# Cross attention scores over 32 partitions per head, with the rows placed by three strided transfers

### What does this kernel compute?

```python
x = x + self_attention(layernorm(x))            # 16 heads of 16 features, 128 queries x 128 keys
x = x + cross_attention(layernorm(x), ctx)      # 16 heads of 8 tokens, 256 queries x 256 keys
x = x + experts(layernorm(x))                   # top 6 of 32 experts, and 2 shared, relu squared

def cross_attention(query, key, value):         # each 128 x 256, transposed first
    q, k, v = heads(query.T @ Wq.T + bq), heads(key.T @ Wk.T + bk), heads(value.T @ Wv.T + bv)
    p = softmax(q @ k.T / sqrt(128))            # 16 x 256 x 256 per batch
    return (join(p @ v) @ Wo.T + bo).T
```

### Which lines change?

Each head's cross rows get 32 partitions of their own in a new tile `XQK`, queries and keys side by side: of every four partitions three hold hi x hi, hi x lo and lo x hi of one feature, and of the fourth ones two hold the parts of the maxima against ones. A score matmul contracts over its head's 32 partitions (`n % 4`) in place of 128. `x1c` keeps its two matmuls of 256 columns per head; `x2c` goes by heads as well, with two matmuls of 256 columns in place of one of 512. The rows are placed by three strided transfers per batch, each for queries and keys at once; the rows of the maxima are cleared by one small transfer before a tile's next use. The two parts of the cross rows come from two ScalarE and two VectorE instructions straight from PSUM; GpSimd's subtraction goes. In both attentions the maxima are doubled by a small VectorE copy, so that one transposition and one transfer bring both parts. The rows of self attention take 9 transfers in place of 13, and its first scores contract over 96 partitions. The split of the expert stage's input into parts moves from ScalarE and VectorE, between the stages, to GpSimd, per batch. The orders of all engines are new.

```diff
     "PE": """
-    pv 2 @3, pv 3 @3, x1c 7 @4, x1c 8 @4, x2c 14 @5, norm @3, x1c 9 @4, xpv 2 @5, attnT @3, x1c 10 @4, x2c 15 @5,
-    x1c 11 @4, wo @3, x1c 12 @4, x1c 13 @4, x3T @6, xpv 3 @5, x1c 14 @4, x1c 15 @4, xqk @3, xnorm 0 @5, p1 0 @2,
-    xmT @4, xnorm 1 @5, p1 1 @2, xattnT @5, p1 2 @2, y @5, x2c 0 @4, p1 3 @2, x2c 1 @4, logits @6, xT @1, x2c 2 @4,
-    x2c 3 @4, mT @2, v @1, x2c 4 @4, x2c 5 @4, xpv 0 @4, x2c 6 @4, x2c 7 @4, qk 0 @1, qk 1 @1, x2c 8 @4, x2c 9 @4,
-    qk 2 @1, qk 3 @1, x2c 10 @4, x2c 11 @4, xpv 1 @4, x2c 12 @4, x1c 0 @3, x1c 1 @3, x2c 13 @4, xv @3, x1c 2 @3,
-    p2 0 @2, x1c 3 @3, p2 1 @2, x1c 4 @3, p2 2 @2, x1c 5 @3, gT @6, p2 3 @2, x1c 6 @3, pv 0 @2, pv 1 @2
+    p1 2 @2, xattnT @5, logits @6, p1 3 @2, y @5, xT @1, x2c 0 @4, x2c 1 @4, x1c 0 @3, mT @2, x2c 2 @4, x1c 1 @3,
+    x2c 3 @4, x1c 2 @3, x2c 4 @4, x1c 3 @3, x2c 5 @4, x1c 4 @3, x2c 6 @4, x1c 5 @3, x2c 7 @4, xpv 0 @4, xpv 1 @4,
+    x2c 8 @4, x1c 6 @3, x1c 7 @3, qk 0 @1, p2 0 @2, qk 1 @1, qk 2 @1, qk 3 @1, p2 1 @2, p2 2 @2, v @1, p2 3 @2,
+    pv 0 @2, pv 1 @2, pv 2 @2, pv 3 @2, x1c 8 @3, x1c 9 @3, x2c 9 @4, norm @2, x1c 10 @3, x2c 10 @4, x2c 11 @4,
+    x1c 11 @3, attnT @2, x2c 12 @4, x1c 12 @3, x1c 13 @3, x2c 13 @4, wo @2, x1c 14 @3, x1c 15 @3, x2c 14 @4, gT @6,
+    x2c 15 @4, xv @3, xqk @2, xpv 2 @4, xpv 3 @4, xmT @3, p1 0 @1, xnorm 0 @4, p1 1 @1, xnorm 1 @4, x3T @5
...
     "SP": """
-    xq_rows @3, xk_rows @3, max_hi_row @2, max_lo_row @2, xv @3, k_rows @1, q_rows @1, gT @6, xmax_hi_row @3,
-    xmax_lo_row @3
+    gT @6, max @1, q_rows @0, k_rows @0, x_reset @1, x_rows @1, xmax @2, xv @2
...
-        xqk_full = sb("xqk_full", [P, 2, D])
-        xqk_hi = sb("xqk_hi", [P, 2, D])
-        xqk_lo = sb("xqk_lo", [P, 2, D])
-        XQ3 = [sb(f"XQ3_{i}", [P, 4, 4, D]) for i in range(2)]
-        XK3 = [sb(f"XK3_{i}", [P, 4, D]) for i in range(2)]
+
+        xqk_parts = sb("xqk_parts", [P, 4, D])
+
+
+        XQK = [sb(f"XQK{i}", [P, 4, 2, D]) for i in range(2)]
+        zero_rows = sb("zero_rows", [2 * H, D])
         XV1 = [sb(f"XV1_{i}", [P, NX, H, 32]) for i in range(2)]
         xnegmax = sb("xnegmax", [P, NX, H])
-        xmax_hi = sb("xmax_hi", [H, D])
-        xmax_lo = sb("xmax_lo", [H, D])
+        xmax_twice = sb("xmax_twice", [P, NX, 2 * H])
+        xmax_hi = sb("xmax_hi", [2 * H, D])
+        xmax_rows = sb("xmax_rows", [2 * H, D])
...
                     for c, ks in enumerate((qk_hi, qk_lo, qk_hi)):
-                        for odd in range(2):
-                            r = 32 * c + 16 * odd
-                            sp.dma_start(K3[side][r:r + 16, :, :], ks[:, 2 + odd, :]).then_inc(k_placed, 16)
+                        sp.dma_start(K3[side][32 * c:32 * c + 32, :, :], ks[:, 2:4, :]).then_inc(k_placed, 16)
                 elif name == "q_rows":
                     if b < 2:
                         sp.wait_ge(consts_set, b + 1)
                     after(sp, qk_lo_done, b)
                     after(sp, pv_in, b - 2)
-                    sp.dma_start(Q3[side][96:98], Q3[side][98:100]).then_inc(q_placed, 16)
                     for c, qs in enumerate((qk_hi, qk_hi, qk_lo)):
                         for odd in range(2):
                             r = 32 * c + 16 * odd
-                            sp.dma_start(Q3[side][r:r + 16, :, odd, :], qs[:, odd, :]).then_inc(q_placed, 16)
-                elif name == "max_hi_row":
-                    after(sp, max_hi_done, b)
-                    sp.dma_start(Q3[side][96:97], max_hi[:]).then_inc(max_placed, 16)
-                elif name == "max_lo_row":
-                    after(sp, max_lo_done, b)
-                    sp.dma_start(Q3[side][97:98], max_lo[:]).then_inc(max_placed, 16)
-                elif name == "xmax_hi_row":
-                    after(sp, xmax_hi_done, b)
-                    sp.dma_start(XQ3[side][96:97], xmax_hi[:]).then_inc(xmax_placed, 16)
-                elif name == "xmax_lo_row":
-                    after(sp, xmax_lo_done, b)
-                    sp.dma_start(XQ3[side][97:98], xmax_lo[:]).then_inc(xmax_placed, 16)
-                elif name == "xk_rows":
-                    if b < 2:
-                        sp.wait_ge(consts_set, 2)
-                    after(sp, xqk_lo_done, b)
-                    after(sp, xpv_in, b - 2, 4, 3)
-                    for c, ks in enumerate((xqk_hi, xqk_lo, xqk_hi)):
-                        sp.dma_start(XK3[side][32 * c:32 * c + 32, :, :], ks[:, 1, :]).then_inc(xk_placed, 16)
-                elif name == "xq_rows":
+                            sp.dma_start(Q3[side][r:r + 16, :, odd, :],
+                                         qs[64 * odd:64 * odd + 64, 0:2, :]).then_inc(q_placed, 16)
+                elif name == "max":
+                    after(sp, max_rows_done, b)
+                    sp.dma_start(Q3[side][96:98], max_rows[:]).then_inc(max_placed, 16)
+                elif name == "xmax":
+                    after(sp, xmax_rows_done, b)
+                    sp.dma_start(XQK[side][11:P:16, :, 0, :], xmax_rows[:]).then_inc(xmax_placed, 16)
+                elif name == "x_reset" and b >= 2:
+                    after(sp, x2c_in, b - 2, 16, 15)
+                    sp.dma_start(XQK[side][11:P:16, :, 0, :], zero_rows[:]).then_inc(x_reset, 16)
+                elif name == "x_rows":
                     if b < 2:
                         sp.wait_ge(cross_set, b + 1)
-                    after(sp, xqk_lo_done, b)
-                    after(sp, xpv_in, b - 2, 4, 3)
-                    sp.dma_start(XQ3[side][96:98], XQ3[side][98:100]).then_inc(xq_placed, 16)
-                    for c, qs in enumerate((xqk_hi, xqk_hi, xqk_lo)):
-                        for hh in range(4):
-                            r = 32 * c + 8 * hh
-                            sp.dma_start(XQ3[side][r:r + 8, :, hh, :],
-                                         qs[32 * hh:32 * hh + 32, 0, :]).then_inc(xq_placed, 16)
+                    after(sp, x2c_in, b - 2, 16, 15)
+                    after(sp, xqk_hi_done, b, 2, 1)
+                    sp.dma_start(XQK[side][0:P:4], xqk_parts[:, 0:3:2, :]).then_inc(x_placed, 16)
+                    after(sp, xqk_lo_done, b, 2, 1)
+                    sp.dma_start(XQK[side][1:P:4], xqk_parts[:, 0:4:3, :]).then_inc(x_placed, 16)
+                    sp.dma_start(XQK[side][2:P:4], xqk_parts[:, 1:3, :]).then_inc(x_placed, 16)
...
                     nc.gpsimd.tensor_tensor(x_bo[:], xres[:, b, :], bo_sb[:], ALU.add).then_inc(x_bo_done, 1)
-                elif name == "xqk":
-                    after(pool, xqk_hi_done, b)
-                    after(pool, xq_placed, b - 1, 13, 12, 16)
-                    after(pool, xk_placed, b - 1, 3, 2, 16)
-                    nc.gpsimd.tensor_tensor(xqk_lo[:].bitcast(F32R), xqk_full[:], xqk_hi[:],
-                                            ALU.subtract).then_inc(xqk_lo_done, 1)
                 elif name == "x3T":
+                    at = slice(b * T, b * T + T)
                     after(pool, x3T_now_done, b)
-                    nc.gpsimd.tensor_copy(x3T[:, :, bass.ds(b * T, T)], x3T_now[:]).then_inc(x3T_kept, 1)
+                    nc.gpsimd.tensor_copy(x3_hi[:, :, at].bitcast(F32R), x3T_now[:]).then_inc(x3_hi_done, 1)
+                    after(pool, x3_hi_done, b)
+                    nc.gpsimd.tensor_tensor(x3_lo[:, :, at].bitcast(F32R), x3T_now[:], x3_hi[:, :, at],
+                                            ALU.subtract).then_inc(x3_kept, 1)
                 elif name == "root":
...
                 elif name == "x2c":
-                    g, kt, pair = n // 4, n // 2 % 2, n % 2
                     slot = bank_of[name, n, b]
                     after(act, x2c_in, b, 16, n)
                     if n % 4 == 0:
-                        after(act, xpv_in, b - 1, 4, g)
-                    h = 4 * g + 2 * pair
-                    nc.scalar.activation(xprobs[:, kt, h:h + 2, :], exp_ring[slot][:]
-                                         .rearrange("p (h t) -> p h t", h=2), ACT.Exp, scale=XSCALE).then_inc(x2c_done, 1)
+                        after(act, xpv_in, b - 1, 4, n // 4)
+                    nc.scalar.activation(xprobs[:, :, n, :], exp_ring[slot][:].rearrange("p (k t) -> p k t", k=NX),
+                                         ACT.Exp, scale=XSCALE).then_inc(x2c_done, 1)
                 elif name == "pv":
                     after(act, pv_in, b)
...
                 elif name == "xqk":
-                    after(act, xqk_full_done, b)
-                    after(act, xqk_lo_done, b - 1)
-                    after(act, xq_placed, b - 1, 13, 12, 16)
-                    after(act, xk_placed, b - 1, 3, 2, 16)
-                    nc.scalar.copy(xqk_hi[:].bitcast(F32R), xqk_full[:]).then_inc(xqk_hi_done, 1)
+                    after(act, xqk_in, b)
+                    after(act, x_placed, b - 1, 3, 2, 16)
+                    for k in range(2):
```

(170 more changed lines are left out.)

32 lines of the change are left out of this document (9 added, 23 removed).

### What does the profiler show before the change?

One profiled execution on the slowest core, in us unless ns is written; L12 is line 12 of the kernel. 1 busy time (PEld: TensorE's weight loads), 2 busy tenths in 40 slices (PEclk: granted clock), 3 DMA queues, 4 the chain that ended last, 5 costly groups with the idle time before them and its releaser, 6 DMA issues.

```text
span 998.4 us, 18915 instructions
## 1 busy us (share of the span) xinstructions
PE 874.2 (88%) x6141; PEld 701.7 (70%) x6144; DVE 583.5 (58%) x1333; ACT 425.1 (43%) x821; POOL 361.2 (36%) x510
## 2 busy tenths in 40 slices
PE   2467988988889898898898779999999999999997
PEld 1345666666666666666664438887989989999996
DVE  2336557877778776787665535644545555554544
ACT  1012555445554455554554253443444434443442
POOL 4011114234442344423433053364453433434341
PEclk9578999999999999999977799999999999999999
DMA  5122221222211222222212003343443453344432
GB/s 179 33 59 53 66 63 47 59 63 67 63 51 53 62 68 59 53 58 62 68 36 70 10 23 117 127 146 119 140 134 130 150 170 129 130 153 146 139 126 95
DMA packets 73153, 89.21 MB, mean 89 GB/s; under 512 B 10416, under 2 KB 55232, under 8 KB 73024
## 3 DMA queue, kind: packets, MB, share of 16 engines
q1 hardware_dynamic: 73056, 88.37, 29.2%
q0 software_dynamic: 32, 0.02, 0.0%
HBM read 59.23 MB, written 2.38 MB: 62 GB/s over the span
## 4 chain that ended last, share of the span: by engine, by line
PE 74%; DVE 11%; issue 8%; ACT 2%; SPq 2%; DMA 2%; POOL 1%; DVEq 0%; ACTq 0%; POOLq 0%
PE bank L1092 20%; PE bank L1080 18%; PE bank L926 8%; PE bank L1021 5%; PE bank L937 5%; PE bank L950 3%; PE bank L915 2%; PE bank L971 2%; PE bank L1029 2%; PE bank L991 2%; PE bank L1040 1%; PE bank L904 1%; PE bank L1003 1%; DMA xres<-x 1%; DVE xnegmax L749 1%
## 5 line engine op out<-in xcount | busy, mean ns | idle before, releaser
L1080 PE MATMUL bank<-XQ,Q 128*128 128x512 f32 x816 | 211.4, 394 | 4.0 <-DVE logits L804 1.1
L749 DVE TENSOR_REDUCE xnegmax<-bank 128x2 f32<-128x512 f32 x256 | 166.3, 685 | 76.7 <-PE bank L926 76.3
L1092 PE MATMUL bank<-Q,K 128*128 128x256 f32 x1088 | 201.9, 283 | 5.8 <-DVE XK L844 5.8
L550 ACT ACTIVATE xprobs<-bank 128x512 f32<-128x512 f32 x256 | 147.1, 597 | 116.4 <-PE bank L937 114.4
L821 DVE SCALAR_TENSOR_TENSOR xprobs<-bank,probs 128x512 f32<-128x512 f32 x136 | 94.0, 691 | 169.0 <-PE bank L1080 159.7
L1092 PEld LDWEIGHTS bank<-Q,K 128*128 128x128 f32 x1088 | 177.2, 189 | 20.1 <-issue 4.9
L605 ACT ACTIVATE K<-xprobs 128x512 fp32r<-128x512 f32 x136 | 86.1, 633 | 203.9 <-DVE xprobs L821 203.7
L1080 PEld LDWEIGHTS bank<-XQ,Q 128*128 128x128 f32 x816 | 143.6, 188 | 28.9 <-issue 3.5
L1092 PE MATMUL bank<-Q,XK 128*128 128x256 f32 x544 | 153.6, 282 | 0.0
L926 PE MATMUL bank<-XK,XQ 128*128 128x256 f32 x512 | 119.1, 333 | 31.9 <-issue 28.8
L476 POOL CAST Q<-w_sb 128x256 fp32r<-128x256 f32 x136 | 54.1, 398 | 213.2 <-PE bank L1092 207.8
(11 more groups left out here) (124 smaller groups left out, 995.5 us busy)
## 6 DMA issues: line engine op xcount, KB each, us to landing
probs<-gates_dram SPq DMA_DIRECT2D x68, 512.0 KB, 4.0
w_sb<-experts SPq DMA_DIRECT2D x68, 256.0 KB, 2.7
K<-qk_hi SPq DMA_DIRECT2D x64, 64.0 KB, 2.4
Q<-qk_hi SPq DMA_DIRECT2D x64, 64.0 KB
XQ<-xqk_hi SPq DMA_DIRECT2D x128, 32.0 KB
XK<-xqk_hi SPq DMA_DIRECT2D x32, 128.0 KB, 3.3
ctx<-ctx_in SPq DMA_DIRECT2D x16, 128.0 KB, 2.0
K<-qk_lo SPq DMA_DIRECT2D x32, 64.0 KB, 2.4
```

The costliest lines, as they stand in the source:

```text
L550: nc.scalar.activation(xprobs[:, kt, h:h + 2, :], exp_ring[slot][:] .rearrange("p (h t) -> p h t", h=2), ACT.Exp, scale=XSCALE).then_inc(x ...
L749: nc.vector.tensor_reduce(xnegmax[:, :, n], scores, AX.X, ALU.max, negate=True).then_inc(x1c_max, 1)
L1080: mm = pe.matmul(bank[4 + u][:], r(w[side][:, c, :]), r(xs[:, c, at:at + 512]), start=(i == 0), stop=(i == len(parts) - 1))
L1092: mm = pe.matmul(bank[tile // 2][:, (tile % 2) * D:(tile % 2 + 1) * D], r(a[u][:, t * P:(t + 1) * P]), r(w[side][:, 2:4, :]), start=False, ...
```

### What were the times without the change?

| | before |
|---|---|
| median of three runs | 1004.77 us (1003.47 to 1004.9) |
| profiled execution | 1000.23 us |
| its span | 998.4 us |
| TensorE busy | 874.2 us, 88% of the span |
| VectorE busy | 583.5 us, 58% |
| ScalarE busy | 425.1 us, 43% |
| GpSimd busy | 361.2 us, 36% |
| mean granted TensorE clock | 0.949 |

### What happened to the run time?

The edit cost 0.76% of the run time.

The kernel after takes 1012.08 us (median of 6 runs, 1004.36 to 1015.27), the kernel before 1003.34 us (1000.63 to 1004.9): a ratio of 1.0076, interval 1.004 to 1.0113. It is slower by about 9 us, where about 39 us less was forecast. The profiled execution took 1004.36 us, the fastest of the six, so the profile shows a little less of the loss than the median.

What follows compares the result with a forecast made beforehand. TensorE was taken as near its limit in attention, busy 27.51 of a 30.7 us turn. 30.7 - 1.9 - 1.0 + 0.3 = 28.1 us, 39 us less over about 15 turns, expert stage unchanged: 966 us, range 928 to 1003.

Steps and rivals of the forecast that it cites:

- the wait for the cross rows: Attention stage, TensorE idle before the first cross score matmul: the 1.9 us wait per turn should go.
- the narrow matmuls' overlap: Cross scores on TensorE, 9.8 us per batch: could fall towards 4 us if quarters by partitions overlap; only 1 us counted.
- added 0.3 us: Attention turn: 0.3 us added in the sum that gives 28.1 us, not itemised there.
- the strongest way to a slower time: Attention: heads' matmuls do not overlap, 2.4 us more per turn, waiting moves elsewhere; 36 us more, 1041 us; slower 0.16.
- 7 us was estimated: Placing the cross rows: four ScalarE and VectorE halves, three issues and landing take 7 us in place of 17.
- 0.6 was named: VectorE in the attention turn: two small copies and a split addition add about 0.6 us; its 23.8 us is the next floor.

### Why was the prediction wrong?

**The main cause.** The forecast was 966 us; the kernel after took 1012.1 us and the kernel before 1003.3 us (1002.2 us in the runs taken beside the experiments). The kernel after is slower because TensorE's granted clock falls in the attention stage when the cross score matmuls contract over 32 partitions. With the new orders and transfers kept and the contraction alone put back to 128 partitions (four heads summed), the clock between 200 and 450 us was 1.00 and the kernel took 954.7 us; with 32 partitions it was 0.85 and 1012.1 us. In the kernel before, a contraction over 32 partitions, put in alone, took the clock from 0.99 to 0.78 and the time from 1002.2 to 1117.9 us. The expert stage is the same to 0.2 us. What it is in the narrow contraction that lowers the clock is not shown (see what stays open).

**The step that failed.** The prediction counted TensorE's work in durations read at full clock. It took a turn of 30.7 us, took off 1.9 us for the wait for the cross rows and 1.0 us for the narrow matmuls' overlap, added 0.3 us, and had 28.1 us. The step that failed is the 1.0 us: in place of it, the narrow contraction made a turn 3.0 us longer (29.4 us with 128 partitions, 32.4 us with 32, orders and transfers the same). The prediction had no term for the clock, and took overlap of matmuls on quarters of the array to be a gain or, at worst, nothing. It also named as the strongest way to a slower time that the matmuls do not overlap. They do: two of them start 10 ns apart at full clock. The loss came another way: in a turn of 33.2 us, two stretches of 7 us ran at a mean clock of 0.51 and 0.52, nearly all of it at the 1.2 GHz level, which takes about 14 x 0.48 = 6.8 us of full-clock work away; the next turn had one such stretch.

**What was right.** The wait for the cross rows went. It was 12.4 us in seven times within 200 us, the longest of TensorE's waits; with the new transfers and 128 partitions it no longer appears. Three transfer issues of 0.61 to 0.63 us each stand for sixteen that ran from 282.4 to 293.9 us, and from the first instruction on the projected rows to the end of the last issue it is 3.05 us; with 2.6 us for the landing, at most 5.7 us, where 7 us was estimated. VectorE's work grew by 0.4 us per turn (23.24 to 23.6 us), where 0.6 was named. All that is not the contraction, by the forecast, was to take 1.9 - 0.3 = 1.6 us from a turn, some 24 us over 15 turns; with the contraction left at 128 partitions a turn shrank by 1.8 us (31.2 to 29.4), so this part of the sum held. Yet the kernel gained 1002.2 - 954.7 = 47 us. The profiles of the two place it: 10.5 us before the first batch's last projection (at 128.05 us before, 117.59 us in that run), 19.6 us in the eleven turns that follow, and 16.3 us from the twelfth batch to the end of the stage. The prediction had no term for the two ends. In the last of these stretches the granted clock was 0.83 before and 0.94 in that run, so there the clock has a part in the gain as well.

**Where the gain went.** About 47 us were gained by all that is not the contraction (orders, transfers, the moved splits, not told apart by any run), and about 57 us (1012.1 - 954.7, from two sets of runs) were given back by the contraction over 32 partitions: a net amount, the loss of clock less whatever the overlap gained. A small net loss hid two large effects.

**What page and trace said.** The Trainium skill, page "TensorEngine Tiling (Array Packing)", section "Theoretical Speedup", promises up to 4x for a small dimension of 32 or less. No run here shows such a gain for the kernel: the rows show the overlap, but at the lower clock that came with the 32 partitions the kernel lost 57 us. The page "TensorE: Matmul & The Clock Gate", section "What's actually happening", says that the clock is set by how busy TensorE has recently been. The trace agrees on the two levels (windows at 0.50 and at 1.00 of full clock), but shows that the busy time of the records is not enough to keep the higher one: TensorE was recorded as busy for 6.99 of 7.00 us at clock 0.51.

**What stays open.** Why the clock falls with 32 partitions is open. That fewer rows of the array are at work would fit: in one and the same order the clock was 1.00 with all rows, 0.85 with four quarters in turn and 0.73 with one quarter alone. But in each run that lost clock TensorE also changed between matmuls on 32 and on 128 partitions, and no run tells this rival from it; that the clock differed with the same changes (0.85 and 0.73) speaks against the changes as the only cause. Whether the clock would hold if only one of the two score steps ran on 32 partitions was not tried. Nor was a kernel that computes the same function on all 128 partitions with the new transfers: the run that took 954.7 us sums four heads, and separating them needs zeros in the other heads' rows, as the kernel before has them.

### What carries over to other kernels?

When a change makes matmuls narrower, look at the granted clock beside the busy share: here 32 partitions in place of 128 cost 57 us under one order and about 116 us under another, and TensorE was recorded as busy for 6.99 of 7.00 us where it ran at half clock. Where a change joins two ideas, run each by itself: here one gained 47 us and the other lost 57 us. Transfers that are issued one after the other by one engine are worth joining where a wait hangs on the last one: here three of 256 KB took the queue 0.61 to 0.63 us each, no longer than the 0.65 to 0.70 us of one of 32 KB.

### What did the runs show of the hardware that was not expected?

- The granted clock fell to 0.50 although TensorE had no longer idle piece than in the kernel before. Between 200 and 400 us the kernel before waited for the cross rows in seven pieces of 1.8 us on average (12.4 us, the longest 2.2 us), and its clock from 200 to 450 us was 0.99; the longest wait of the kernel after there was 0.5 us, and its clock was 0.85. It fell twice in one turn and once in the next; in the turn taken apart, each time in or behind a run of cross score matmuls on 32 partitions. The busier turn had the lower clock: TensorE was recorded as busy for 31.98 of 33.20 us at 0.79, and with the same order on 128 partitions for 27.02 of 29.10 us at 1.00.
- The loss depends on which quarter of the array neighbours use. In the same order of work, the clock between 200 and 450 us was 0.73 when every cross score matmul read the same 32 partitions, 0.85 with four quarters in turn, and 1.00 with all 128 partitions.
- Matmuls on different quarters by partitions overlapped (starts 10 ns apart); on the same 32 partitions, or on all 128, neighbours started at least 112 ns apart.
- A strided transfer of 256 KB took 0.61 to 0.63 us of the queue to issue and 2.6 us to land; before, each transfer of 32 KB took 0.65 to 0.70 us to issue.
